# Windowed attention inside a macaron block: 32-bit scores with head-masked queries, values projected into block-diagonal form

## What was changed

Queries, keys, scores and the head-0-token products are kept in 32 bits. There is one projection of queries and one of keys; ScalarE writes the queries four times, each time with the rows of all but one of four heads set to zero by a scale per partition (`of_head`), and the keys once. A score matmul takes 32 rows of one group of four heads and the queries masked for one head. The casts and VectorE's corrections are gone. The copy `aTr` is gone as well: a block of 32 tokens is the stationary operand of four matmuls, one per strip of 32 output partitions, with value weights in which only the columns of one head of each group are kept (`wv_head`). ScalarE then copies whole banks into `vbd`. Two waits of VectorE are added in `norms`.

```diff
-    SLOTS = 9
+    SLOTS = 5
-        slots = (None, *banks[4:6], *banks[0:4], *banks[4:6], banks[0])
+        slots = (None, *banks[4:6], *banks[0:3])
...
+            nc.gpsimd.memset(wv_head[:, :, :], 0.0).then_inc(const_done, 1)
...
+                for base, step, mult in ((0, -HD, 1), (HD - 1, HD, -1)):
+                    settle(nc.gpsimd.affine_select(out=of_head[sj, :], in_=of_head[sj, :], compare_op=ALU.is_ge,
+                                                   fill=0.0, base=base, pattern=[[step, HP]], channel_multiplier=mult))
...
-                if project:
-
-                    pool.wait_ge(aT_done, i + 2)
-                    if middle:
-                        pool.wait_ge(pj_full, SLOTS * (i + 1))
-                    nc.gpsimd.tensor_tensor(
-                        aTr[:, :, :, :],
-                        aT[:, :].rearrange("p (q k) -> p q k", k=QB)[:, :, None, :].broadcast_to([P, NQ + 1, HP, QB]),
-                        ones[:, :, None, None].broadcast_to([P, NQ + 1, HP, QB]), ALU.mult).then_inc(aTr_done, 1)
...
-                    for k in (1, 2):
-                        act.wait_ge(pj_full, SLOTS * b + k)
-                        nc.scalar.copy(hi_q[:, k - 1, :], slots[k]).then_inc(hi_done, 1)
+                    u = 1 - par(i, odd)
+                    act.wait_ge(pj_full, SLOTS * b + 1)
+                    for h in range(HP):
+                        last = nc.scalar.activation(q_head[:, u, h, :], slots[1][:, 0:S], ACT.Copy,
+                                                    scale=of_head[:, h:h + 1])
+                    last.then_inc(qk_done, 1)
+                    act.wait_ge(pj_full, SLOTS * b + 2)
+                    nc.scalar.copy(k_all[:, u, :], slots[2][:, 0:PADS]).then_inc(qk_done, 1)
...
-                    for k in range(3, 7):
-                        act.wait_ge(pj_full, SLOTS * b + k)
-                        nc.scalar.copy(hi_k[:, k - 3, :], slots[k][:, 0:PADS]).then_inc(hi_done, 1)
-                    values(b, 1 - par(i, odd), finish)
+                    values(b, u, finish)
...
-                    for j in range(HP):
-                        sj = slice(QB * j, QB * (j + 1))
-                        last = nc.scalar.copy(
-                            vbd[sj, u, first:first + m, :, j, 0:HD].rearrange("p q g d -> p (q g) d"),
-                            slots[k][sj, 0:m * D].rearrange("p (n h d) -> p n h d", h=HP, d=HD)[:, :, j, :])
-                    last.then_inc(vb_done, 1)
+                    first, m = 4 * (k - 3), (4 if k < 5 else 1)
+                    nc.scalar.copy(
+                        vbd[:, u, first:first + m, :, :, 0:HD].rearrange("p q g h d -> p (q g h) d"),
+                        slots[k][:, 0:m * D].rearrange("p (n d) -> p n d", d=HD)).then_inc(vb_done, 1)
...
+                if project and not (isinstance(b, int) and b == 0):
+                    dve.wait_ge(aln_done, b)
+                if route and not (isinstance(m, int) and m == 0):
+                    dve.wait_ge(ln_done, BASE[1] + m)
...
-            def queries_keys(b, u):
-
-                for k in range(1, 7):
-                    dve.wait_ge(hi_done, 6 * b + k)
-                    ...
-                    nc.vector.scalar_tensor_tensor(out=out_rows, in0=high, scalar=neg[:, 0:1], in1=slots[k][:, 0:n],
-                                                   op0=ALU.mult, op1=ALU.add).then_inc(qk_done, 1)
...
-                    for g in range(HG):
-                        last = nc.tensor.matmul(gb[0:NH, 0:S], q0[:, u, g, :], krow[:, u, g, WIN:WIN + S],
-                                                start=(g == 0), stop=(g == HG - 1))
-                    last.then_inc(gs_full, 1)
+                    nc.tensor.matmul(gb[0:NH, 0:S], q0[:, u, :, :].rearrange("p g h -> p (g h)"),
+                                     k_all[:, u, WIN:WIN + S], start=True, stop=True).then_inc(gs_full, 1)
...
-                            sh = slice(QB * h, QB * h + QB)
+                            sh, sg = slice(QB * h, QB * h + QB), slice(QB * g, QB * g + QB)
                             last = nc.tensor.matmul(sc[sh, g, 2 * QB * q:2 * QB * (q + 1)],
-                                                    qrow[sh, u, g, QB * q:QB * (q + 1)],
-                                                    krow[sh, u, g, QB * q:QB * (q + 2)], start=False,
+                                                    q_head[sg, u, h, QB * q:QB * (q + 1)],
+                                                    k_all[sg, u, QB * q:QB * (q + 2)], start=False,
...
-                    for g in range(HG):
-                        at = S0_AT + t * NH + g * HP
-                        nc.tensor.matmul(ob[:, at:at + HP], qrow[:, u, g, t * P:(t + 1) * P], k0[:, u, g, :],
+                    s0 = ob[:, S0_AT + t * NH:S0_AT + (t + 1) * NH].rearrange("p (g h) -> p h g", h=HP)
+                    for h in range(HP):
+                        nc.tensor.matmul(s0[:, h, :], q_head[:, u, h, t * P:(t + 1) * P], k0[:, u, :],
                                          start=True, stop=True)
...
-                    if k < 3:
-                        for n in range(2):
-                            last = nc.tensor.matmul(o[:, n * S:(n + 1) * S], wqr[:, 2 * k - 2 + n, :],
-                                                    aT[:, WIN:WIN + S], start=True, stop=True)
-                    elif k < 7:
-                        last = nc.tensor.matmul(o[:, 0:PADS], wkr[:, k - 3, :], aT[:, :], start=True, stop=True)
+                    if k == 1:
+                        last = nc.tensor.matmul(o[:, 0:S], wqT[:, :], aT[:, WIN:WIN + S], start=True, stop=True)
+                    elif k == 2:
+                        last = nc.tensor.matmul(o[:, 0:PADS], wkT[:, :], aT[:, :], start=True, stop=True)
                     else:
-                        if k == 7:
-                            pe.wait_ge(aTr_done, b + 1)
-                        for n in range(4 if k < 9 else 1):
-                            q = 4 * (k - 7) + n
-                            last = nc.tensor.matmul(
-                                o[:, n * D:(n + 1) * D],
-                                aTr[:, q, :, :].rearrange("p h k -> p (h k)"), wvT[:, :],
-                                start=True, stop=True)
+                        for n in range(4 if k < 5 else 1):
+                            q = 4 * (k - 3) + n
+                            for h in range(HP):
+                                last = nc.tensor.matmul(o[QB * h:QB * (h + 1), n * D:(n + 1) * D],
+                                                        aT[:, QB * q:QB * (q + 1)], wv_head[:, h, :],
+                                                        start=True, stop=True)
```

More of the change, by code:

```diff
@@ L140, in macaron_kernel @@
         wnat = sb("wnat", [P, 4, D])
-        wqr, wkr = sb("wqr", [P, HG, P]), sb("wkr", [P, HG, P])
+        wqT, wkT = sb("wqT", [P, D]), sb("wkT", [P, D])
         wvT, woT = sb("wvT", [P, D]), sb("woT", [P, D])
+        wv_head = sb("wv_head", [P, HP, D])
         identb = sb("identb", [P, P], BF16)
@@ L146, in macaron_kernel @@
         strip = sb("strip", [P, HP])
-        strip16 = sb("strip16", [P, HG, NH])
+        of_head = sb("of_head", [P, HP])
         headrow = sb("headrow", [NH, D])
         fold = sb("fold", [P, QB])
-        row_no = sb("row_no", [P, 1], I32)
-        row_bit = sb("row_bit", [P, 2], I32)
-        neg_q, neg_k = sb("neg_q", [P, 1]), sb("neg_k", [P, 1])
         ones = sb("ones", [P, 1])
@@ L156, in macaron_kernel @@
         aT = sb("aT", [P, PADS])
[L157 to L162, removed]
+        q_head = sb("q_head", [P, 2, HP, S])
+        k_all = sb("k_all", [P, 2, PADS])
+        k0 = sb("k0", [P, 2, HG])
+        q0 = sb("q0", [P, 2, HG, HP])
         vbd = sb("vbd", [P, 2, NQ + 1, HG, HP, HD + 1])
@@ L221, in macaron_kernel @@
         aln_done, aT_full, aT_done = (sem(n) for n in ("aln_done", "aT_full", "aT_done"))
-        pj_full, hi_done, qk_done, vb_done, vp_done, bd_done = (
-            sem(n) for n in ("pj_full", "hi_done", "qk_done", "vb_done", "vp_done", "bd_done"))
+        pj_full, qk_done, vb_done, vp_done, bd_done = (
+            sem(n) for n in ("pj_full", "qk_done", "vb_done", "vp_done", "bd_done"))
         sc_full, mx_done, mxd_done, sub_done, exp_done, pt_done = (
@@ L231, in macaron_kernel @@
         atT_full, atT_done, wo_full, res_done = (sem(n) for n in ("atT_full", "atT_done", "wo_full", "res_done"))
-        aTr_done = sem("aTr_done")
-        signs_chain, lack_done, ob_done, beside_done = (
-            sem(n) for n in ("signs_chain", "lack_done", "ob_done", "beside_done"))
+        lack_done, ob_done, beside_done = (
+            sem(n) for n in ("lack_done", "ob_done", "beside_done"))
         NEWTON = 3
@@ L243, in macaron_kernel @@
         N_WEIGHT_LOADS = 7
-        N_CONSTS = 10
+        N_CONSTS = 11
         b1t_done = sem("b1t_done")
@@ L455, in _ @@
                 nc.gpsimd.memset(carrier[:, c:c + 1], 0.0).then_inc(carried[c], 1)
```

(99 more changed lines are left out.)

## The computation

```python
# x: (16, 256, 128) f32; 16 heads of 8; 8 experts, top 2, hidden 512
def attn(x):                      # Wq, Wk, Wv, Wo: 128 x 128
    q, k, v = (proj(x, W).reshape(B, S, 16, 8).transpose(0, 2, 1, 3) for W in (Wq, Wk, Wv))
    scores = einsum('bnsd,bntd->bnst', q, k) * 8 ** -0.5
    # seen: |s - t| <= 16, and all of row 0 and column 0 (one global token)
    scores = where(mask, scores, -inf)
    out = einsum('bnst,bntd->bnsd', softmax(scores), v)
    return out.transpose(0, 2, 1, 3).reshape(B, S, 128) @ Wo.T

def moe(x):                       # router, top 2 of 8 experts, relu MLP 128 -> 512 -> 128
    ...

x = x + 0.5 * moe(layernorm(x))
x = x + attn(layernorm(x))
x = x + 0.5 * moe(layernorm(x))
```

## Baseline

| | before |
|---|---|
| time, median of 3 runs | 869.04 us (867.51 to 870.63) |
| profiled execution, span | 865.1 us |
| TensorE matmul busy | 595.7 us (69%), 8869 instructions |
| TensorE weight load busy | 481.9 us (56%) |
| VectorE busy | 655.8 us (76%) |
| ScalarE busy | 359.4 us (42%) |
| GpSimd busy | 490.8 us (57%) |

### Its profile

One profiled execution on the slowest core, in us unless ns is written; L12 is line 12 of the kernel. 1 busy time (PEld: TensorE's weight loads), 2 busy tenths in 40 slices (PEclk: granted clock), 3 DMA queues, 4 the chain that ended last, 5 costly groups with the idle time before them and its releaser, 6 DMA issues.

```text
span 865.1 us, 27122 instructions
## 1 busy us (share of the span) xinstructions
PE 595.7 (69%) x8869; PEld 481.9 (56%) x8886; DVE 655.8 (76%) x2130; ACT 359.4 (42%) x1084; POOL 490.8 (57%) x724
## 2 busy tenths in 40 slices
PE   0533019999992778787787878787752299999920
PEld 0422017778782566676666666666641178787810
DVE  6665638888884687888888888888965388888843
ACT  0211405555560455544444445555520155565500
POOL 7477754777774333555555555555553057777730
PEclk9999999999997899999899999999975599999965
DMA  9111232222222000000000000000000422222237
GB/s 283 50 50 52 72 71 63 73 76 73 73 71 62 13 14 15 27 27 26 24 24 24 24 24 24 24 14 15 14 14 16 84 67 73 73 73 78 67 117 198
DMA packets 63434, 49.06 MB, mean 57 GB/s; under 512 B 7602, under 2 KB 56786, under 8 KB 63380
## 3 DMA queue, kind: packets, MB, share of 16 engines
q1 hardware_dynamic: 52116, 28.53, 12.9%
q0 software_dynamic: 9088, 18.76, 6.5%
q10 hardware_dynamic: 2176, 1.07, 0.8%
HBM read 25.36 MB, written 22.97 MB: 56 GB/s over the span
## 4 chain that ended last, share of the span: by engine, by line
PE 33%; POOL 28%; issue 14%; DVE 9%; ACT 8%; DMA 5%; SPq 1%; POOLq 1%; ACTq 0%; DVEq 0%
POOL dispatch_rows L601 13%; PE psum L1434 5%; ACT vbd L706 4%; PE psum L1415 4%; POOL aTr L508 3%; PE psum L1416 3%; PE psum L1417 3%; PE psum L1435 3%; PE psum L1436 3%; POOL result_rows L614 3%; PE psum L1347 3%; PE psum L1426 2%; PE psum L1404 2%; DMA xn<-result_rows 1%; POOL att L554 1%
## 5 line engine op out<-in xcount | busy, mean ns | idle before, releaser
L614 POOL DMA_INDIRECT result_rows<-ysb,y_row x156 | 181.9, 1166 | 57.0 <-issue 57.0
L601 POOL DMA_INDIRECT dispatch_rows<-xn,slot_i x128 | 133.1, 1040 | 40.9 <-issue 40.9
L770 ACT ACTIVATE r<-psum,b_t 128x256 f32<-128x256 f32 x312 | 122.4, 475 | 26.3 <-PE psum L1417 23.0
L1434 PE MATMUL psum<-w2h,rh 128*128 x624 | 115.0, 222 | 0.6 <-DVE rl L1115 0.4
L1436 PE MATMUL psum<-w2h,rl 128*128 x624 | 113.6, 219 | 0.0
L1435 PE MATMUL psum<-w2l,rh 128*128 x624 | 113.6, 219 | 0.0
L593 POOL TENSOR_TENSOR carrier<-ones 128x1 f32<-128x1 f32 x102 | 21.2, 208 | 155.5 <-ACT xn L743 101.0
L1115 DVE TENSOR_TENSOR rl<-r,rh 128x512 f16<-128x512 f32 x156 | 100.5, 685 | 0.0
L1111 DVE CAST rh<-r 128x512 f16<-128x512 f32 x156 | 66.4, 427 | 38.8 <-ACT r L770 36.0
L1415 PE MATMUL psum<-gh,w1h 128*128 128x256 f16 x312 | 86.8, 278 | 1.4 <-DVE gl L1106 0.7
L1416 PE MATMUL psum<-gl,w1h 128*128 128x256 f16 x312 | 86.6, 278 | 0.0
(11 more groups left out here) (225 smaller groups left out, 1515.9 us busy)
## 6 DMA issues: line engine op xcount, KB each, us to landing
xg<-dispatch_rows SPq DMA_DIRECT2D x78, 130.0 KB
yg<-result_rows SPq DMA_DIRECT2D x32, 128.0 KB
xn<-result_rows SPq DMA_DIRECT2D x32, 128.0 KB, 2.9
result_rows<-ysb,y_row POOLq DMA_INDIRECT x156
xres<-in_L_attn_x_dram SPq DMA_DIRECT2D x4, 512.0 KB, 6.1
w1f<-in_L_ffn_W_dram SPq DMA_DIRECT2D x1, 2048.0 KB, 9.4
dispatch_rows<-xn,slot_i POOLq DMA_INDIRECT x128
out_dram<-xres SPq DMA_DIRECT2D x4, 512.0 KB, 3.5
```

The source lines that it names most:

```text
L601: pool.indirect_dma_start(xs, bass.IndirectOffsetOnAxis(ap=slot_i[:, u, k, t:t + 1], axis=0), xn[:, place_of(ffn, m, u, t), k, :], None).t ...
L614: pool.indirect_dma_start(ys, bass.IndirectOffsetOnAxis(ap=y_row[:, u, h:h + 1], axis=0), ysb[:, u, h, :], None).then_inc(stored[u], 16)
L770: ins = nc.scalar.activation(r[:, u, j, :], hidden, ACT.Relu, bias=b1_t[:, bass.ds(t, 1), j], scale=1.0 / WSCALE)
L1434: nc.tensor.matmul(o, rh[:, u, j, a], wh, start=False, stop=False)
```

## A guess before measuring

Each attention batch was taken as a ring over GpSimd, TensorE and VectorE, no one engine bounding it alone. 2.5 us net per batch over 16 batches, 40 us, less about 1 us of set-up, gave 830 us, range 806 to 858.

## Timing with the edit

New time over old: 1.130, so slower.

The changed kernel takes 982.5 us, median of 4 runs (976.88 to 987.64), against 868.27 us before, also of 4 runs: a ratio of 1.130, 95% interval 1.125 to 1.136. It is 114 us slower, about 7 us for each of the 16 batches.

The account below looks back on a forecast made before the run.

Parts of the forecast that it names:

- the forecast gain of 40 us: Attention stage: 2.5 us net per batch over 16 batches, from GpSimd's copy (2.1 us) and part of VectorE's 3.1 us.
- TensorE's sum stays near zero: TensorE per batch: about 3.7 us saved on projections, set against longer scores (1.45 to about 3.5 us) and key-0 scores (1.6 more).
- The saved casts: ScalarE in the attention stage: it loses some 2 us per batch of casts and strips.
- The strips side by side: Value projections on TensorE: 72 passes over four column strips run at once, 2.5 us per batch instead of 9.9.
- The way to slower that it named: Column strips run one after another: TensorE gains 7 us per batch, time about 890 us; chance of slower 0.10.

Follow-up runs that it names:

- the scores' part alone: Changed kernel with GpSimd's `aTr`, the 9 value matmuls and ScalarE's strip copies of the kernel before: 1013.2 us, ratio 1.169.
- the values' part alone: Kernel before with `wv_head`, the 36 strip matmuls, whole-bank copies and VectorE's two waits, 16-bit halves kept: 857.3 us, ratio 0.989.

## Review

### Why the prediction was wrong

It forecast 830 us and the kernel takes 982.5 us. The main cause is that the scores' operands became 32-bit: with queries and keys alone rounded to 16 bits, and the new order of the work kept, the kernel takes 866.4 us, so the type is worth 116 us, more than the 114 us that were lost. The new way to project the values does not make the kernel slower: put alone into the kernel before, it gives 857.3 us against 868.0 us. Those 866.4 us also show a second error: without any cost of 32 bits the forecast gain of 40 us would not have come either.

- **"TensorE's sum stays near zero" is the step that failed.** The forecast took it that what TensorE gains and loses cancels: it set 3.7 us fewer projections of queries and keys per batch against 2.05 us more for the scores and 1.6 us more for the scores of key 0, the new sizes of these two without a row that shows them. Measured, TensorE's matmuls are busy 79 us longer (674.8 us against 595.7), 4.9 us per batch, and its holes without a semaphore grew from 6 to 55 us, 3 us more per batch. The projections were sized nearly rightly (3.4 us less per batch), and so were the scores' matmuls (57.8 us in 16 batches, 3.6 us each, against 3.5 forecast). The scores of key 0 were not: 45.0 us against 5.7 us, 2.5 us more per batch. Their 256 passes move only four columns each, and the weight loads fill their time (45.2 us of loads beside 45.0 us of matmuls): such a load of 128 x 128 weights in 32 bits takes a median of 192 ns in a beat with 2.6 us for the 16 passes and of 333 ns in one with 3.4 us, at a granted clock of 0.50, where one in 16 bits took 97 ns before. The Trainium skill, page "TensorE: Matmul & The Clock Gate", section "Weight-path perf modes — Fast Weight Load (FWL) and DoubleRow", says that the fast weight load is on for 128 weights unless the input is FP32; 192 ns against 97 ns agree with it in direction. The rest of the 79 us lies in work that the forecast held constant: the weighing, 25 us more, and the value projections, 21 us more, both at a lower clock.
- **What the forecast left out altogether was the supply of instructions.** Each 32-bit matmul is two passes and two weight loads in the trace (4096 records for the scores, where 16 bits had 2048), so a pass of TensorE's attention loop grew from about 1440 to about 2120 instructions, and the instruction queue moved 1.43 MB instead of 0.52 MB. TensorE stood 54 us (31.6 + 13.5 + 9.1) ahead of the mask matmuls, the scores and the scores of key 0 with no semaphore to wait for. With the loop written out for TensorE alone, same work, the kernel took 947.6 us: 35 us were due to the loop, whose stall ahead of the mask matmuls fell from 13.5 to 0.5 us, while 29 us of holes in the scores stayed and the queue still moved 1.25 MB. In that straight-line code the hole stands 17 score matmuls earlier in each beat, as a block boundary in the code would, and a wait for data would not. With 16-bit operands, about 1575 instructions a pass, the queue moved 0.57 MB and 11 us of holes were left. The Trainium skill, page "Runtime: NRT & Kernel Launch", section "Instruction fetch mechanics", says that TensorE's instruction memory holds 2048 instructions and is refilled 256 at a time, and that a branch to code that is not held stalls. The trace agrees on the stall (3.2 to 3.6 us behind the branch) and on the step of 256 (128 matmuls and 128 loads between two holes). As a length of loop that stays in the engine the 2048 does not hold here: with the scores' part alone, about 1910 instructions a pass, the hole of 3.4 us behind the branch was there, and at about 1660 it was not.
- **The granted clock was taken for constant.** It fell from 0.924 to 0.834 over the execution, to 0.77 in the attention, between full speed, 2.4 GHz, and half of it, 1.2 GHz. The weighing, which the change leaves as it was, went from 60.0 to 84.7 us, and back to 62.7 us with 16-bit operands. Beats of 30 us show a granted clock of 0.62 to 0.83, against 0.93 to 1.00 in beats of before. The clearest case is the value projections: right behind a wait of 3.1 us they run at a granted clock of 0.50 to 0.61, and with the router matmuls moved, so that this wait no longer stands ahead of them, they took 38.5 us in place of 59.8. What lowers the clock in the weighing was not found. A lower mean clock need not make the kernel slower than before: with 16-bit operands it was 0.869 against 0.924, and the kernel took 866.4 us against 867.5. What the clock costs of the 114 us was not separated.
- **The saved casts opened a wait.** ScalarE now makes exp, four masked copies and the keys one behind the other, and TensorE, with little left to project, reaches the router matmuls first: 47.5 us of waiting for `xT`, the transposed tokens of the router, against 5.4 us before. With the router matmuls behind the value projections the kernel took 951.1 us, 31 us less; of the TensorE time this gave back, 39 us were the wait and 21 us the value projections' lower clock behind it, and 25 us went into a longer wait for the expert choice. This is a second part of the loss and overlaps with the others; the parts do not add up one by one.
- **The strips side by side were read rightly.** From eight small matmuls over four strips the forecast took that matmuls on four column strips run at once: with the values' part alone 72 strip passes took 2.17 us at full clock, against 2.5 us forecast. In the changed kernel they took 3.7 us a batch (59.8 us in all), mostly at the lower clock. The way to slower that it named, strips one after another, did not come about; the loss came from another side.
- **The gain itself was too large.** The forecast credited 2.5 us per batch for GpSimd's copy and VectorE's corrections. With the values' part alone the wait for the copy (18.6 us) went, and that for the normalised tokens rose from 34.8 to 48.3 us; in all the kernel became 11 us faster, 0.7 us per batch. With all of the change, but queries and keys rounded to 16 bits, nothing was left: TensorE waited 42.4 us for the normalised tokens and 38.1 us for `xT`, and the value projections behind that wait took 59.4 us. So the time saved on GpSimd and VectorE turned for the most part into waits of TensorE and slower matmuls behind them.

Still open is how the 116 us divide between extra passes and weight loads, missing code and lower clock. Of this kernel's loss writing out the loop gave back 35 us and moving the router matmuls 31 us; the two were not tried together, and the rest was only seen in the traces.

### What to carry to other kernels

Count the instructions of a loop pass as well as their time, weight loads and double passes of 32-bit matmuls included: here a loop of about 1660 instructions ran without a stall behind its branch, and one of about 1910 stalled for 3.4 us. A matmul with few columns costs its weight load, so it is the last place for 32-bit weights: the scores of key 0 went from 5.7 to 45.0 us. And before crediting an engine's saved time in a pipeline, ask what the next wait in its order will be, and which matmuls stand right behind it.

### What the runs showed of the hardware that I had not expected

- Code comes at a bounded rate: in the changed kernel's scores 128 matmuls with their loads take 2 us and the next 128 start 3.73 us after the first. Written out in a straight line, the scores kept one hole of about 2 us in most beats, 29 us in all, and it moved by 17 matmuls, 34 instructions, from one beat to the next.
- For the scores of key 0 a 128 x 128 weight load took 192 to 333 ns in 32 bits (medians of two beats) and 97 ns in 16 bits, and sixteen four-column 32-bit passes took 2.6 to 3.4 us where eight in 16 bits took 0.38 us.
- Half-clock stretches spread over the attention although TensorE's busy time rose: 5 to 8 tenths of full clock. Matmuls right behind a wait of about 3 us mostly ran at or near half clock: the 72 passes of the value projections took up to 4.1 us (granted clock 0.50) against 2.17 us at 1.00, so such a wait can cost more than its own length.
